# A rescheduled attention kernel: new places for loads, statistics, transposes and tasks, biases added later, and matmuls on ones

## What was changed

The loads are issued in another order; row statistics run earlier on VectorE, their scales for tiles 2 to 7 on GpSimd, two copies on ScalarE. Tasks have new places, before the outputs of a window (EARLY) or behind them (LATE). The transposes of a step's output use the identity; the value biases are made in a task "b" and added by GpSimd where queries are updated, and in the two places that need the first set's outputs. The premises of the convergence test are computed in five parts. Four matmuls on ones stand before the first transposes, two behind them, four ahead of the first scores and three behind the first set's turn; nothing reads them.

```diff
-TASKS = {2: [("p", 7)], 3: [("kq", 2)], 5: [("p", 8)],
-         7: [("t", 0)], 8: [("kq", 3)], 9: [("p", 9)],
-         10: [("p", 10)], 11: [("q", (1, 0))], 12: [("t", 1)], 13: [("p", 11)],
-         14: [("kq", 4)], 15: [("t", 2)], 16: [("p", 12)], 17: [("x", 0)],
-         18: [("q", (1, 1))], 19: [("t", 3)], 20: [("kq", 5)], 21: [("lr", 0)],
-         22: [("p", 13)], 23: [("t", 4)], 24: [("lg", 0)],
-         26: [("q", (1, 2))], 27: [("t", 5)], 28: [("lg", 1)], 29: [("f", 0)],
-         30: [("q", (2, 0))], 31: [("t", 6)], 32: [("kq", 6)], 33: [("m", 0)],
-         34: [("h", 0)], 35: [("t", 7)], 36: [("q", (1, 3))], 37: [("m", 1)],
-         38: [("h", 1)], 39: [("t", 8)], 40: [("q", (1, 4))], 41: [("rs", 0)],
-         43: [("t", 9)], 44: [("q", (1, 5))], 45: [("t", 10)], 46: [("a", 0)],
-         48: [("s", 0)], 49: [("q", (1, 6))], 50: [("t", 11)], 51: [("y", 0)],
-         53: [("t", 12)], 56: [("t", 13)], 58: [("t", 14)]}
+
+EARLY = {2: [("p", 7)], 4: [("b", 0)], 9: [("p", 8)], 12: [("t", 1)], 13: [("p", 9)], 16: [("q", (1, 1))], 17: [("p", 10)],
+         20: [("t", 3)], 21: [("p", 11)], 24: [("t", 4)], 25: [("p", 12)], 28: [("t", 5)], 29: [("p", 13)],
+         32: [("q", (2, 0))], 33: [("lg", 1)], 36: [("t", 7)], 37: [("q", (1, 3))], 40: [("q", (1, 4))], 41: [("h", 0)],
+         46: [("q", (1, 5))], 47: [("rs", 0)], 50: [("q", (1, 6))], 51: [("s", 0)]}
+LATE = {3: [("kq", 2)], 5: [("kq", 3)], 6: [("t", 0)], 10: [("q", (1, 0))], 14: [("t", 2)], 18: [("kq", 4)],
+        22: [("q", (1, 2))], 23: [("x", 0)], 26: [("kq", 5)], 27: [("lr", 0)], 30: [("t", 6)], 31: [("lg", 0)],
+        34: [("kq", 6)], 35: [("f", 0)], 38: [("t", 8)], 39: [("m", 0)], 42: [("t", 9)], 43: [("m", 1)], 44: [("t", 10)],
+        45: [("h", 1)], 48: [("a", 0)], 49: [("t", 11)], 52: [("t", 12)], 53: [("y", 0)],
+        56: [("t", 13)], 58: [("t", 14)]}
+TASKS = {i: EARLY.get(i, []) + LATE.get(i, []) for i in sorted({*EARLY, *LATE})}
 SLOT = {task: i for i, tasks in TASKS.items() for task in tasks}
 ORDER = [task for i in sorted(TASKS) for task in TASKS[i]]
-OWN = [task for task in ORDER if task[0] in ("x", "lr", "lg", "f", "m", "h", "rs", "a", "s", "y")]
+OWN = [task for task in ORDER if task[0] in ("b", "x", "lr", "lg", "f", "m", "h", "rs", "a", "s", "y")]
...
-QUICK, EASY = (4, 3, 3, 2, 1), (6, 5, 4, 3, 2)
-HASTY = [("kq", 3), ("q", (1, 0)), ("q", (1, 6))]
+LEADS = {("kq", 3): (2, 2, 2, 1, 1), ("kq", 4): (5, 4, 4, 3, 2), ("kq", 5): (5, 4, 4, 3, 2), ("kq", 6): (5, 4, 4, 3, 2),
+         ("q", (1, 0)): (4, 3, 3, 2, 1), ("q", (1, 1)): (4, 3, 3, 2, 1)}
+PREMISES = 44
+PICKED = (1, 0, 3, 2)
 
 
 def before(task, stage):
 
-    return (QUICK if task in HASTY else EASY)[stage]
+    return LEADS.get(task, (6, 5, 4, 3, 2))[stage]
...
-            sp.dma_start(layer_s[:, :, :], layers[:, FIRST_LAYER:FIRST_LAYER + 4, :]).then_inc(weights_in, 16)
+            sp.dma_start(mix_s[:, 0:4, :], mixes[:, 0:4, :]).then_inc(mixes_in[0], 16)
             tokens_in(0)
+            tokens_in(1)
             sp.dma_start(mix_s[:, 4:, :], mixes[:, 4:, :]).then_inc(mixes_in[1], 16)
             columns_in(0)
-            tokens_in(1)
+            tokens_in(2)
             columns_in(1)
+            columns_in(2)
             sp.dma_start(pick_s[:, :, :, :], pick).then_inc(pick_in, 16)
-            sp.dma_start(den_s[:, :], den).then_inc(den_in, 16)
-            for i in range(2, len(ROW_PARTS)):
-                columns_in(i)
-                tokens_in(i)
+            tokens_in(3)
+            columns_in(3)
...
+            def premises(part):
+
+
+                if part:
+                    steps.wait()
+                if part == 0:
+                    steps.done(dve.tensor_scalar(need[:, :], col["fac"], -1.0, 1.0, ALU.mult, ALU.add))
+                    steps.done(dve.tensor_reduce(flags[:, 8:9], tsc[:, :], AX_X, ALU.min))
+                    steps.done(dve.tensor_scalar(flags[:, 3:4], shift[:, :], -0.5 * SPREAD_MAX, None, ALU.is_lt))
+                if part == 1:
...
-            def first_keys_high():
-
-                dve.wait_ge(k0_full, 1)
-                dve.tensor_copy(kq_parts[:, 0, 0, 0, :], sc[:, 2, 0:T]).then_inc(k0_high, 1)
...
                 if r == 0:
-                    dve.wait_ge(tt_copied, s + 1)
-                    change = firsts[:, b]
+                    dve.wait_ge(first_biased, 1)
                 else:
                     dve.wait_ge(moved, b + 1)
-                    change = d_new[:, b % 2]
+                change = d_new[:, b % 2]
...
             row_stats(0)
+            row_stats(1)
             mixed_values()
             row_scales(0)
             dve.wait_ge(scales_ready, 1)
             dve.tensor_reduce(flags[:, 1:2], tsc[:, :], AX_X, ALU.max).then_inc(highest_ready, 1)
+            dve.wait_ge(x_in[2], 16)
+            row_sums(range(4, 6))
             weights_out()
-            biases_out()
-            row_stats(1)
+            row_sums(range(6, 8))
+            row_variances(2)
             first_tile(0)
             first_tile(1)
+            first_tile(2)
             half_variance(0)
             half_variance(1)
             dve.wait_ge(half_summed, 2)
             steps.done(dve.tensor_scalar(hv[:, 0], var[:, 0], HD * EPS, -0.5, ALU.add, ALU.mult))
-            row_scales(1)
-            first_tile(2)
             first_tile(3)
             dve.wait_ge(guessed, 1)
             refine(steps, var[:, 0], hv[:, 0], yy[:, 0], nt[:, 0], 0).then_inc(refined, 1)
             normed_keys(0)
             normed_queries(0)
             variance(1)
-            row_stats(2)
-            first_keys_high()
-            row_scales(2)
             first_lows()
+            pick_out(0)
             normed_keys(1)
             normed_queries(1)
-            pick_out(0)
             set_out(1)
             variance(2)
             pick_out(3)
...
                     consume(task)
                 if i == 2:
                     normed_keys(2)
+                for b in sets(i, SUMMED):
+                    variance(b)
                 if i == 4:
                     row_stats(3)
                     row_scales(3)
...
-                    premises()
+                if 0 <= i - PREMISES < 5:
+                    premises(i - PREMISES)
...
+            def biased(b):
+
+
+                pool.wait_ge(own_used, OWN_OF["b", 0] + 1)
+                some = slice(0, HALVES[b] * D // 2)
+                tiles = slice(QT * b, QT * b + QT)
+                by = bias[:, 3 * D:][:, some].unsqueeze(1)
+                steps.done(pool.tensor_tensor(qc[:, tiles, some], qc[:, tiles, some],
+                                              by.to_broadcast([P, QT, HALVES[b] * D // 2]), ALU.add))
+                steps.wait()
+
+            def with_biases(to, of):
+
+                return pool.tensor_tensor(to, of, bias[:, 2 * D:3 * D].unsqueeze(1).to_broadcast([P, QT, D]), ALU.add)
...
+                biased(b)
...
             scales()
-            turns()
             shifts()
+            row_scales(1)
+            row_scales(2)
             pool.wait_ge(wkd_ready, 1)
             weighed(0)
             pool.wait_ge(q_first, 1)
             weighed(1)
             first_refined(1)
+            pool.wait_ge(q_first, 2)
...
+                if i == SLOT["t", 0]:
+                    pool.wait_ge(tt_copied, 1)
+                    with_biases(d_new[:, 0], firsts[:, 0]).then_inc(first_biased, 1)
...
-            act.dma_start(mix_s[:, 0:4, :], mixes[:, 0:4, :]).then_inc(mixes_in[0], 16)
+            act.dma_start(layer_s[:, :, :], layers[:, FIRST_LAYER:FIRST_LAYER + 4, :]).then_inc(weights_in, 16)
...
+            act.wait_ge(bias_full, 1)
+            act.activation(bias[:, 0:2 * D], pp[:, 1, 0:2 * D], ACT.Copy).then_inc(bias_ready, 1)
             guess_rows(1)
-            act.wait_ge(bias_ready, 1)
-            act.activation(bias[:, 2 * D:].rearrange("p (h a e) -> p h a e", a=2, e=HD),
-                           pp[:, 1, 2 * D:].rearrange(apart, a=2, e=HD), ACT.Copy).then_inc(bias_v_ready, 1)
+            guess_rows(2)
             half_square(0)
             half_square(1)
             values_out(0)
+            values_out(1)
             guess_first(0)
-            values_out(1)
             values_out(2)
             act.wait_ge(qk_first, 4)
             act.activation(sq[:, 1], qk[:, :, QT:2 * QT, :], ACT.Square).then_inc(squared, 1)
             values_out(3)
-            act.wait_ge(q0_full, 1)
-            act.activation(kq_parts[:, 0, 1, 0, :], sc[:, 3, 0:T], ACT.Copy).then_inc(q0_high, 1)
+            keys_and_queries_out(4)
+            values_out(4)
+            first_high(0, k0_full, k0_high)
+            first_high(1, q0_full, q0_high)
             guess_first(1)
-            guess_rows(2)
-            for t in range(BY_DVE, FIRST_TILES):
-                keys_and_queries_out(t)
-                values_out(t)
+            keys_and_queries_out(5)
+            values_out(5)
             pick_out(1)
...
```

(104 more changed lines are left out.)

112 lines of the change are left out of this document (47 added, 65 removed).

## What the kernel has to compute

```python
xn = layernorm(x)                                  # rows of 128
q = (ln(xn)*lna) @ Wq.T + bq ; k = (ln(xn)*lnb) @ Wk.T ; v = (ln(xn)*lnb) @ Wv.T + bv
for i in range(3):
    qp = q @ lq.T + lqb ; kp = k @ lk.T + lkb ; vp = v @ lv.T + lvb   # per head, 8 x 8
    sq, sk = ln(qp)*lnc / sqrt(temp), ln(kp)*lnd
    out = softmax(sq @ sk.T / sqrt(8)) @ vp
    converged = mean(abs(out - prev)) < thr + fac*mean(...)  and i > 0
    if converged: attention = out; stop            # one test over all tokens
    q, prev, attention, temp = q + out, out, out, temp + 0.005
s = attention @ Wo.T + bo
mask = argmax((xn @ m1) @ m2 + mb, -1)             # one of 64 columns in each of 8 blocks
ffn = relu(xn @ w1[:, mask]) @ w2[mask] + b2
return x + s * silu(ffn)
```

## Where the time went without the edit

| | |
|---|---|
| median of 3 runs | 177.52 us (177.16 to 178.08) |
| the profiled execution | 177.75 us |
| its slowest core's span | 175.6 us (cores 170.7 to 175.6) |
| busy: PE / ACT / DVE / POOL | 140.4 / 123.8 / 95.3 / 64.4 us |
| chain that ended last, by engine | PE 53%, DVE 27%, ACT 8%, issue 4%, DMA 4% |
| mean granted TensorE clock, by core | 0.923 to 0.938 |

### Its profile

How to read it: one execution, slowest core, us unless ns; L and a number is a source line. 1 busy time by engine, 2 the same in 40 slices (tenths; PEclk the granted TensorE clock), 3 DMA queues, 4 the chain that set the end, 5 groups by cost and what they waited for, 6 DMA issues and landing times.

```text
span 175.4 us, 4274 instructions; the slowest of 8 cores (170.7 to 175.6 us)
## 1 busy us (share of the span) xinstructions
PE 140.4 (80%) x1656; PEld 69.6 (40%) x1656; DVE 95.3 (54%) x270; ACT 123.8 (71%) x174; POOL 64.4 (37%) x152
## 2 busy tenths in 40 slices
PE   7389725799787794798897989898989988999930
PEld 7387212133332241534433344444445533454520
DVE  5426995638475449385644666554543447443350
ACT  2022738559979586469697898798898898989600
POOL 2800868522434747106005836243344104211010
PEclk9999975569999999699999999999999999999995
DMA  4798300443405240250272021245122203022000
GB/s 100 218 184 171 146 2 0 126 119 119 125 1 167 75 120 4 71 168 6 78 217 68 0 68 56 60 137 166 40 83 62 64 26 99 0 74 81 4 2 15
DMA packets 22634, 14.56 MB, mean 83 GB/s; under 512 B 1549, under 2 KB 21645, under 8 KB 22606
## 3 DMA queue, kind: packets, MB, share of 16 engines
q1 hardware_dynamic: 22318, 13.93, 28.4%
q10 hardware_dynamic: 288, 0.28, 1.0%
HBM read 8.83 MB, written 5.37 MB: 81 GB/s over the span
## 4 chain that ended last, share of the span: by engine, by line
PE 53%; DVE 27%; ACT 8%; issue 4%; DMA 4%; POOL 1%; ACTq 0%; DVEq 0%
PE f_pp L2542 40%; PE f_sc L2542 8%; ACT f_e_sb L2521 5%; DMA f_mix_s<-in_mixes 4%; DVE f_kq_parts L1989 2%; DVE f_kq_parts L1991 2%; PE f_pp L2613 2%; PE f_pp L2589 2%; DVE f_r_new L2057 1%; DVE f_qk L1915 1%; DVE f_var L1942 1%; DVE f_rden L2028 1%; DVE f_stat L1864 1%; DVE f_v_sb L1929 1%; DVE f_o_t L2016 1%
## 5 line engine op out<-in xcount | busy, mean ns | idle before, releaser
L2521 ACT ACTIVATE f_e_sb<-f_sc 128x1024 f32<-128x1024 f32 x112 | 106.7, 1026 | 20.9 <-PE f_sc L2542 20.4
L2542 PE MATMUL f_pp<-f_e_sb,f_v_sb 128*32 128x256 f32 (+1 forms) x896 | 60.1, 387 | 0.2 <-issue 0.2
L2542 PEld LDWEIGHTS f_pp<-f_e_sb,f_v_sb 128*32 128x32 f32 (+1 forms) x896 | 22.3, 103 | 26.3 <-issue 8.4
L2542 PE MATMUL f_sc<-f_kq_res 32*128 32x256 f16 x448 | 22.9, 280 | 5.0 <-ACT f_e_sb L2521 2.0
L2542 PE MATMUL f_pp<-f_turn,f_o_t 128*128 128x128 f32 x112 | 17.3, 299 | 5.8 <-DVE f_q_parts L2008 2.4
L2542 PEld LDWEIGHTS f_pp<-f_turn,f_o_t 128*128 128x128 f32 x112 | 14.4, 201 | 10.0 <-DVE f_q_parts L2008 3.6
L2542 PEld LDWEIGHTS f_sc<-f_kq_res 32*128 32x128 f16 x448 | 6.7, 93 | 29.0 <-ACT f_e_sb L2521 14.5
L2028 DVE RECIPROCAL f_rden<-f_pp 128x32 f32<-128x32 f32 (+1 forms) x15 | 5.2, 345 | 21.2 <-PE f_pp L2542 21.2
L2542 PE MATMUL f_pp<-f_w_all,f_xt 128*128 128x512 f32 x16 | 10.9, 769 | 2.5 <-DVE f_o_t L2016 1.5
L2016 DVE COPY f_o_t<-f_pp 128x512 f32<-128x512 f32 (+1 forms) x15 | 9.8, 654 | 4.8 <-PE f_pp L2542 4.8
L2392 POOL TENSOR_TENSOR f_d_new<-f_o_new,f_firsts 128x256 f32<-128x256 f32 x5 | 3.6, 728 | 21.3 <-DVE f_o_new L2036 21.3
(11 more groups left out here) (191 smaller groups left out, 196.8 us busy)
## 6 DMA issues: line engine op xcount, KB each, us to landing
f_kq_res<-f_q_scr SPq DMA_DIRECT2D x14, 256.0 KB, 2.9
f_q_scr<-f_q_parts SPq DMA_DIRECT2D x16, 128.0 KB, 2.1
f_q_scr<-f_kq_parts SPq DMA_DIRECT2D x12, 128.0 KB, 1.9
f_k_scr<-f_kq_parts SPq DMA_DIRECT2D x6, 256.0 KB, 2.5
f_kq_res<-f_k_scr SPq DMA_DIRECT2D x6, 256.0 KB, 3.6
f_row_s<-in_rows SPq DMA_DIRECT2D x1, 608.0 KB
f_xt<-in_x_t SPq DMA_DIRECT2D x1, 384.0 KB, 10.7
f_x_sb<-in_x_rows SPq DMA_DIRECT2D x1, 384.0 KB, 11.1
```

The lines of the kernel that those rows point to most:

```text
L2521: act.activation(e_sb[:, n % EUNITS, :].rearrange("p (a x) -> p a x", a=UNIT), sc[:, ring(UNIT * n):ring(UNIT * n) + UNIT, :], ACT.Exp, sc ...
L2542: return pe.matmul(out_, l, r, start=start, stop=stop)
```

## On the chip

The kernel now needs 1.3% less time.

| | before | after |
|---|---|---|
| median | 177.8 us (4 runs, 177.16 to 179.21) | 175.94 us (4 runs, 174.82 to 176.99) |
| ratio, 95% interval | | 0.9874 [0.9825, 0.9923] |
| the profiled execution | 177.75 us | 174.82 us |
| its slowest core's span | 175.6 us | 173.0 us |
| busy: PE / ACT / DVE / POOL | 140.4 / 123.8 / 95.3 / 64.4 us | 137.0 / 123.5 / 93.6 / 70.7 us |

The kernel is faster by 1.3% by the ratio, 2.2 us of 177.8; 7.0 us were forecast.

A forecast was written before the change was run, and what follows sets the result against it. From the first scores on, ScalarE and TensorE were taken to share the bound. Terms of 3 + 2 + 2.5 gave 7.5 us, of which 7 were kept: 170.5 us, in 8 of 10 cases between 166.0 and 176.0.

The forecast's parts named there:

- the term for the new order: Tasks placed ahead of or behind outputs may gain a microsecond of ScalarE's idle time, GpSimd's bias sums cost one: zero.
- The beginning: Ahead of the first scores: statistics and scales off VectorE's chain give 2.5 us, with copies on ScalarE and fewer waits 3.
- The clock: TensorE between 32.4 and 38.4 us: ones keep the clock at 1.0 instead of 0.57; 2 of 2.6 us counted.
- The premises of the convergence test in five parts: VectorE block at 67.30 to 69.26 us, cut and moved late: gives back 2.0 and about 1.5 us, 2.5 counted.
- strongest way to the other side: First updates later through GpSimd, earlier (1, 1) set waits, TensorE stalls 3 to 4 us several times, clock drops: 179.5 us.

## Looking back

### Why the prediction was wrong in size and right in direction

The forecast was 170.5 us, faster by 7.0; measured were 175.94 us against 177.8 us, a ratio of 0.9874, or 2.2 us. The time lay inside the range of 166 to 176 us, by a hair. Faster was right; the size was more than three times too large.

**The main cause: a term that the sum didn't have.** ScalarE takes the root of a set's variance between two exponentials, in program order. The keys and queries of tokens are normed set by set; for the three later sets (4 to 6) VectorE summed the variance a window ahead of that root before the change. The change put both into the same window, with VectorE's sum behind the output copies and updates that it takes out there; set 3, whose sum and root shared a window before too, was squared there as well. ScalarE waited 7.9 us for sums in four waits, 1.5 us before the change. With the sums moved ahead of those tasks, and nothing else, the wait fell to 1.5 us and the kernel, compared with the one before on the same chip, went from 1.6 us to 5.6 us faster (171.39 us in one run against 177.48 us). That 4.0 us is the largest loss that an experiment shows, set against the 4.8 us between the forecast gain of 7.0 us and the measured 2.2 us. The step that failed is the term for the new order: the prediction had set the new places of the tasks and GpSimd's additions to zero in sum, looking at TensorE's load and not at which in-order engine waits for which. A gain that the sum didn't have either, the turns below, hid further losses.

**The beginning, forecast as 3 us from statistics taken out of the start: right, but not kept.** The first exponential started 3.9 us earlier (26.0 to 22.1 us, mean of the cores). The first 16 exponentials then took 27.2 us and not 21.0. Set 3, now turned three windows earlier, plays a part: back in its old window these exponentials took 24.1 us, though the next twelve gave back 2.3 us.

**The clock, forecast as 2 us from matmuls on ones that keep it full: right in its first stretch only.** Without the thirteen matmuls on ones the kernel was slower by 1.3 us, and the intervals of the two ratios to the kernel before overlap. They lift the clock between 22 and 34 us, from between 0.57 and 0.72 without them to between 0.86 and 1.00 with them, but from 34 to 50 us it was 0.79 on six of eight cores either way, and 0.88 to 1.00 before the change. TensorE idled 2.18 us there for the keys of set 3, which stood behind VectorE's statistics of tiles 8 to 13. Moving those statistics alone took the wait away and gave 0.4 us, which is no finding, with the clock at 0.83 to 0.96 on the four cores that can be compared. With set 3 back in its old window all eight cores had 0.90 to 1.00. The fall comes with the early place of set 3, which the prediction hadn't looked at.

**The premises of the convergence test in five parts, forecast as 2.5 us: wrong.** Exponentials 28 to 32, where the block stood, did become 4.0 us faster. But with the block put back whole, in a window of the new order, the kernel took the same time within 0.2 us and these exponentials the same 5.7 us. The chain ran through the block, and I took its share of the chain for its price. In those two windows a set's turn, with 1.4 us of VectorE work behind the block, had its place too and is now elsewhere; that this made the difference is argued from the order and was not tried alone.

**The turn of the outputs: not in the sum at all.** I had taken a transpose and a matmul for the same price. An output is turned back to tokens in up to four blocks of 128 x 128, and that takes 1.17 us by matmul and 0.60 us by transpose; the kernel has 15 such turns. With the matmul put back, identity in place of the bias matrix, the kernel was 5.9 us slower. This single term is larger than the whole measured gain.

**What stays open.** The start (3.9 us), the ones (1.3), the turns (5.9) and the late sums (4.0 the other way) would leave the kernel 7.1 us faster, and its mean span is 1.6 us shorter. So 5.5 us, more than the late sums cost, are not accounted for. The early place of set 3 has a part in them, less than its 1.8 us, since some of that is its late sum. Exponentials 64 to 112 took 51.1 us before, 53.4 after and 54.5 with the sums first, so their loss isn't from the sums; windows 32 to 55 now hold 22 tasks where they held 19. What these tasks and GpSimd's new bias additions (5.5 us busy in the eight updates and 1.5 us elsewhere) cost was not tried alone. The parts needn't add up either, since a lead gained ahead of a wait is partly waited away.

The prediction's strongest way to the other side, 179.5 us through late updates on GpSimd that stall TensorE and drop the clock, named the right kind of loss (a later partner in an in-order program, and the clock after it), but between the wrong engines, and made the kernel less fast rather than slower.

### What to carry to other kernels

When tasks get new windows, list for every in-order engine what it waits for at that place and what now stands ahead of it on the engine that delivers; sums of 0.7 us that stood behind a window's tasks cost 4 us of time in four places, and moving one loop ahead gave it back. Idle time in front of the main instruction isn't all idle time of the engine: here it fell by 5.7 us while waits of small instructions between grew by 6.4. A block on the chain is worth its length only if nothing else would end the wait a moment later; try it by putting it back.

### What the runs showed of the hardware that was not expected

- A float32 turn of 128 x 128 blocks costs half as much by transpose as by a matmul with the identity: 56 against 112 matrix instructions, 9.8 against 18.3 us busy. The Trainium skill, "TensorE: Matmul & The Clock Gate", in "Terms", has transpose mode four times faster for float32; this kernel's records show a factor of 1.9 in busy time (18.3 us by matmul, 9.8 by transpose).
- A tiny VectorE operation took four times as long when a GpSimd addition began just before it. On six of the eight cores of the changed kernel the operation (f_v, 6 numbers a lane) ahead of set 3's keys took 0.73 to 0.75 us, TensorE then idled 2.17 us and the clock from 34 to 50 us was 0.79. On the other two it took 0.17 us, TensorE idled 1.60 us in that place, and the clock was 1.00 and 0.94. The long ones started with GpSimd's new bias addition and ended with it; core 4, VectorE and GpSimd:

```profile
39.80 0.74 DVE L1873 TENSOR_SCALAR f_v<-f_mv 128x6 f32<-128x6 f32 x1
```

```profile
39.80 0.72 POOL L2362 TENSOR_TENSOR f_qk<-f_qk,f_bias 128x256 f32<-128x256 f32 x1
```

  On core 0 both start at 38.45 us and the operation takes 0.17 us. It turns on which of the two is first: VectorE by 2 and 5 ns on the two cores with 0.17 us, GpSimd by 4 to 14 ns on the six others. The Trainium skill, "SBUF — State Buffer", in "Terms", says that VectorE and GpSimd share a pair of ports that one of them holds for its whole instruction while the other is blocked; the two durations agree with that. The 0.57 us don't settle the clock by themselves. Without the ones, core 0 had the long operation and the 2.17 us of idle time, and a clock of 1.00 in that stretch; with the variances first all cores had the short one, and three of the eight fell to 0.79.
- The thirteen ones took 3.7 us of TensorE by their records on core 4, and the kernel was no slower for them: with them it took 1.3 us less, a weak finding by its size.
